# Interleaving a projection-and-routing stage with attention, and merging two expert stages, in a two-layer transformer kernel

**Profiler page.** One profiled execution on the slowest core, in us unless ns is written; L12 is line 12 of the kernel. 1 busy time (PEld: TensorE's weight loads), 2 busy tenths in 40 slices (PEclk: granted clock), 3 DMA queues, 4 the chain that ended last, 5 costly groups with the idle time before them and its releaser, 6 DMA issues. The chain is left out here.

```text
span 2039.3 us, 30951 instructions
## 1 busy us (share of the span) xinstructions
PE 1686.1 (83%) x7445; PEld 1014.7 (50%) x7446; DVE 1028.4 (50%) x2629; ACT 723.5 (35%) x1537; POOL 592.6 (29%) x703
## 2 busy tenths in 40 slices
PE   7996669767774867999999965534999999999998
PEld 4665536445552431333333334422666666666665
DVE  3555949823334767888888724532222222222222
ACT  2221135224442442777777731100222222222222
POOL 0001135257771101211221213442222333223322
PEclk9997579855556996999999976656999999999999
DMA  3004110056665997555666339960112221122111
GB/s 129 31 21 196 62 39 0 1 142 161 161 138 155 302 297 159 140 140 139 146 147 146 99 105 85 118 49 11 31 29 31 31 31 29 29 31 31 30 31 27
DMA packets 172467, 187.73 MB, mean 92 GB/s; under 512 B 32898, under 2 KB 146979, under 8 KB 171395
## 3 DMA queue, kind: packets, MB, share of 16 engines
q1 hardware_dynamic: 142946, 147.88, 30.0%
q0 software_dynamic: 28480, 38.89, 11.3%
q10 hardware_dynamic: 992, 0.40, 0.1%
HBM read 117.62 MB, written 67.86 MB: 91 GB/s over the span
## 5 line engine op out<-in xcount | busy, mean ns | idle before, releaser
L2302 PE MATMUL d_ps<-W,d_xT 128*128 x1136 | 368.7, 468 | 1.2 <-ACT d_xT L2354 1.2
L1683 DVE TENSOR_REDUCE t_nm<-t_ps 128x1 f32<-128x512 f32 x512 | 317.6, 683 | 56.0 <-PE t_ps L1564 55.9
L2393 DVE SCALAR_TENSOR_TENSOR d_a<-d_th,d_ps 128x352 f32<-128x352 f32 x142 | 74.1, 522 | 462.1 <-ACT d_th L2363 358.6
L1641 ACT ACTIVATE t_pr<-t_ps 128x512 f32<-128x512 f32 x512 | 265.0, 604 | 72.2 <-PE t_ps L1574 71.5
L2302 PEld LDWEIGHTS d_ps<-W,d_xT 128*128 128x128 f32 x1136 | 205.7, 191 | 116.0 <-issue 26.4
L1564 PE MATMUL t_ps<-t_ks,t_qs 96*128 96x512 bf16 x512 | 202.2, 398 | 25.3 <-DMA t_ks<-qk 20.3
L2341 PE MATMUL d_ps<-W,d_bT 128*128 (+1 forms) x852 | 213.8, 393 | 2.1 <-issue 0.8
L1574 PE MATMUL t_ps<-t_qs,t_ks 108*128 108x512 bf16 x512 | 193.0, 382 | 3.4 <-ACT t_pr L1641 2.9
L2256 POOL DMA_INDIRECT d_xg<-rows,d_idx x71 | 69.5, 979 | 415.7 <-DMA d_idx<-slots 354.6
L2341 PEld LDWEIGHTS d_ps<-W,d_bT 128*128 128x128 f32 (+1 forms) x852 | 150.2, 189 | 48.0 <-issue 31.7
L1583 PE MATMUL t_ps<-t_pr,t_va 128*32 128x512 f32 x1024 | 136.4, 605 | 0.1
(11 more groups left out here) (250 smaller groups left out, 2575.3 us busy)
## 6 DMA issues: line engine op xcount, KB each, us to landing
e_w<-in_w SPq DMA_DIRECT2D x128, 128.0 KB, 2.7
qk<-p_part SPq DMA_DIRECT2D x96, 128.0 KB, 3.1
acc<-b_zero SPq DMA_DIRECT2D x8, 1024.0 KB, 10.6
p_acc<-acc SPq DMA_DIRECT2D x16, 512.0 KB, 5.8
v_heads<-p_v SPq DMA_DIRECT2D x8, 1024.0 KB, 5.3
t_va<-v_heads SPq DMA_DIRECT2D x32, 256.0 KB, 5.0
t_qs<-qk SPq DMA_DIRECT2D x32, 192.0 KB, 3.2
t_ks<-qk SPq DMA_DIRECT2D x32, 192.0 KB, 3.8
```

What stands on the lines that cost most here:

```text
L1641: act.activation(pr[:, x % NPR, :], ps[:, NBANK + x % NBANK, :], ACT.Exp, scale=float(HD) ** -0.5)\
L1683: dve.tensor_reduce(nm[u][:, x:x + 1], ps[:, x % NBANK, :], AX.X, ALU.max, negate=True)\
L2302: last = pe.matmul(ps[:, HB + 2 * half + w, 0:HH], xT[u][:, d, :], m.W[:, bass.ds(off + ((w * DT + d) * H2 + half * HH), HH)], start=(d == ...
L2393: dve.scalar_tensor_tensor(a[:, half, :], th[:, half, :], 1.0, ps[:, HB + 2 * half, 0:HH], ALU.add, ALU.mult)\
```

**Old kernel.**

- time, median of 3 runs: 2037.5 us (2028.35 to 2040.34)
- the profiled execution: 2040.98 us, span 2039.3 us
- TensorE matmul / VectorE / ScalarE / GpSimd busy: 1686.1 / 1028.4 / 723.5 / 592.6 us

**Computes.**

```python
x = x + tanh(g_xattn[0]) * attn0(layernorm(x), ctx)     # 1 head of 256, causal
x = x + tanh(g_ffn[0])   * moe0(layernorm(x))           # 64 experts, top 6, capacity 96, plus a shared expert
x = x + tanh(g_xattn[1]) * attn1(layernorm(x), ctx)     # 16 heads of 16, then @ Wo.T
x = x + tanh(g_ffn[1])   * moe1(layernorm(x))           # 8 experts, top 2

def moe0(x):                       # sigmoid router, 6 of 64, at most 96 tokens per expert
    ...
    hmid = gelu(einsum('ech,ehf->ecf', xs, w1), approximate=True)     # F = 128
    y = einsum('ecf,efh->ech', hmid, w2)
    ...                            # times the pair weights, scatter-added by token
    shared = gelu(x @ sw1.T, approximate=True) @ sw2.T                # F = 512
    return out + shared

def moe1(x):                       # softmax router, top 2, weights normalised
    h = silu(einsum('td,ehd->teh', x, W1)) * einsum('td,ehd->teh', x, W3)
    return einsum('te,ted->td', cw, einsum('teh,edh->ted', h, W2))
```

**Patch.**

`shared_0` and `experts_0` become one block, `moe_0`: five batches of the shared expert come first, beside the search; the other three are cut into 24 pieces, one behind every second expert. The gelu is one activation. The experts' two hidden and two output banks become one each. `finish_1` goes into `attention_1`: the work of a batch is cut into 17 numbered pieces (`q`), issued one at a time, from three groups behind its last division on, between the steps of the groups of later batches. A group's result stays in SBUF instead of passing through DRAM. The probability scores get two PSUM banks instead of three, all pieces share one bank, and every buffer of the moved stage is single. The `q` and `k` buffers lie in the space of the last two experts' weights, which are therefore loaded behind the last probability scores.

```diff
+def moe_0(nc, m):
+    EARLY = 5
+    EVERY = 2
...
+        HB, SB, XB, MB, YB = 0, 2, 4, 6, 7
...
+        def late_piece(e):
+            if e % EVERY or e // EVERY >= 2 * CT * (B - EARLY):
+                return None
+            return EARLY + e // EVERY // (2 * CT), e // EVERY % (2 * CT)
...
+            def gather(e):                          # GpSimd
+                u = e % NB
+                if e >= NB:
+                    pool.wait_ge(y_out, e - NB + 1)
+                    apart(m, pool)
+                pool.indirect_dma_start(xg[u][:, :], None, m.rows[:, :],
+                                        bass.IndirectOffsetOnAxis(ap=m.slots0[:, e:e + 1], axis=0)).then_inc(x_in[u], 16)
...
+            for e in range(E0):                     # TensorE
+                if e + 2 < E0:
+                    rows(e + 2)
+                if e + 1 < E0:
+                    first_layer(e + 1)
+                second_layer(e)
+                if late_piece(e):
+                    n, piece = late_piece(e)
+                    if piece < FT:
+                        hidden(n, piece)
+                    else:
+                        second(n, piece - FT)
...
+                act.activation(ge[e % 2][:, :], ps[:, MB, 0:CAP], ACT.Gelu_apprx_tanh).then_inc(g_done, 1)
...
+            for r in range(ROUNDS):                 # VectorE
+                find(m.keyT[:, :], eight[r % 2][:, :], 2 * r)
+                dve.tensor_copy(cand[:, r * R8:(r + 1) * R8], eight[r % 2][:, :]).then_inc(kept, 1)
+                if r % 3 == 2:
+                    add_shared(r // 3)
+            dve.wait_ge(moved, 32)
+            for r in range(ROUNDS):
+                find(both[:, :], first[:, r * R8:(r + 1) * R8], 2 * ROUNDS + 2 * r)
+            slots()
+            for n in range(ROUNDS // 3, B):
+                add_shared(n)
```

```diff
 def attention_1(nc, m):
-    NBANK = 3
+    NBANK, NPB = 3, 2
...
+    W_LATE = 2
...
+        O, X, E = NBANK + NPB, NBANK + NPB + 1, NBANK + NPB + 2
...
+        def piece(s, n, done):
+            for back in (2, 1):
+                q = s + NB * CT * (back - 1) - 3 * CT
+                if q >= 0 and done[back]:
+                    yield q, n - back
...
+            def part(k, n, w, live, done):          # TensorE; the steps of before are left out
+                for b in range(CT):
...
+                    for q, batch in piece(CT * w + b, n, done):
+                        if q in (0, 1):
+                            att_turned(batch, q)
+                        elif q in (2, 3):
+                            projected(batch, q - 2)
+                        elif q in (7, 8):
+                            h_turned(batch, q - 7)
+                        elif q == 9:
+                            logits(batch)
+                        elif q == 14:
+                            places(batch)
...
+            def part(k, n, w, live, done):          # VectorE
+                for b in range(CT):
+                    for j in range(HG):
+                        if live[0]:
+                            maximum(k, w, b, j)
+                        if j == 1:
+                            for q, batch in piece(CT * w + b, n, done):
+                                if q == 3:
+                                    added(batch, 0)
+                                elif q == 4:
+                                    added(batch, 1)
+                                    statistics(batch, 0)
+                                elif q == 5:
+                                    statistics(batch, 1)
+                                    variances(batch)
+                                elif q in (6, 7):
+                                    normalised(batch, q - 6)
+                                elif q == 10:
+                                    shifted(batch)
+                                elif q == 12:
+                                    scores(batch)
...
+                                elif q == 16:
+                                    slotted(batch)
...
+                if isinstance(k, int) and k == GROUPS + 2:     # the DMA queue
+                    sp.wait_ge(z_done, STEPS * GROUPS)
+                    for e in range(E1 - W_LATE, E1):
+                        for p in range(4):
+                            weights(e, p)
...
 def flamingo_kernel(nc, ins, out):
-                shared_0(nc, m)
-                experts_0(nc, m)
+                moe_0(nc, m)
...
         attention_1(nc, m)
-        finish_1(nc, m)
         experts_1(nc, m)
```

More of the change, by code:

```diff
@@ L748, in _ @@
             sp.dma_start(both[:, CAP:2 * CAP], cand[E0:2 * E0, :]).then_inc(moved, 16)
+            for e in range(NB, E0):
+                weights(e)
         @block.gpsimd
@@ L766, in _ @@
+            for e in range(AHEAD):
+                gather(e)
+            for e in range(E0):
+                if e + AHEAD < E0:
+                    gather(e + AHEAD)
+                scatter(e)
+            for u in range(NB):
+                pool.wait_ge(added[u], 16 * (E0 // NB))
         @block.tensor
         def _(pe):
-            pe.wait_ge(w_in, 32)
-            def hidden(n):
-                for f in range(FT):
[L773 to L787, removed]
-                for t in range(CT):
[L790 to L794, removed]
@@ L796, in _, with hidden, second @@
-            hidden(0)
-            chunks(pe, body)
+            def hidden(n, f):
+                at_least(pe, sg_done, FT * n + f - 1)
+                for d in range(DT):
+                    last = pe.matmul(ps[:, HB + f % 2, :], sw1[:, d, f * P:(f + 1) * P], m.hT_all[:, d, n * S:(n + 1) * S],
+                                     start=(d == 0), stop=(d == DT - 1))
+                last.then_inc(sh_done, 1)
+            def second(n, t):
+                pe.wait_ge(sg_done, FT * (n + 1))
+                if n:
+                    pe.wait_ge(x_done, CT * (n - 1) + t // 2 * 2 + 2)
+                for f in range(FT):
+                    last = pe.matmul(ps[:, SB + t // 2, (t % 2) * D:(t % 2 + 1) * D], g[n % 2][:, f, t * P:(t + 1) * P], sw2[:, f, :],
+                                     start=(f == 0), stop=(f == FT - 1))
+                last.then_inc(sy_done, 1)
@@ new lines, in rows, with first_layer @@
+            def rows(e):
+                u, v = e % NB, e % 2
+                pe.wait_ge(x_in[u], 16 * (e // NB + 1))
+                at_least(pe, xT_out, e - 1)
+                for d in range(DT):
+                    last = pe.transpose(ps[:, XB + v, d * P:d * P + CAP], xg[u][:, d * P:(d + 1) * P], m.ident[0:CAP, 0:CAP])
+                last.then_inc(xT_done, 1)
+            def first_layer(e):
+                u, v = e % NB, e % 2
+                pe.wait_ge(w_in[u], 32 * (e // NB + 1))
+                pe.wait_ge(xT_out, e + 1)
+                at_least(pe, g_done, e)
+                for d in range(DT):
+                    last = pe.matmul(ps[:, MB, 0:CAP], w1[u][:, d, :], xgT[v][:, d, :], start=(d == 0), stop=(d == DT - 1))
+                last.then_inc(f_done, 1)
@@ new lines, in second_layer @@
+            def second_layer(e):
+                u, v = e % NB, e % 2
+                pe.wait_ge(g_done, e + 1)
+                at_least(pe, y_out, e)
+                pe.matmul(ps[0:CAP, YB, 0:D], ge[v][:, :], w2[u][:, :], start=True, stop=True).then_inc(y_done, 1)
+            pe.wait_ge(sw_in, 32)
+            for f in range(FT):
+                hidden(0, f)
+            for n in range(EARLY):
+                if n + 1 < EARLY:
+                    for f in range(FT):
+                        hidden(n + 1, f)
+                for t in range(CT):
+                    second(n, t)
@@ new lines, in _ @@
+            pe.wait_ge(found, 4 * ROUNDS)
+            pe.transpose(ps[0:CAP, XB, 0:E0], first[:, :], m.ident[0:E0, 0:E0]).then_inc(firstT, 1)
+            pe.wait_ge(tok_step, 2)
+            rows(0)
+            rows(1)
+            first_layer(0)
+            for e in range(E0):
+                if e + 2 < E0:
[9 more added lines that the diff above has]
+                        second(n, piece - FT)
@@ L799, in _, with shared_gelu @@
         @block.scalar
         def _(act):
[L801 to L814, removed]
+            def shared_gelu(n, f):
+                act.wait_ge(sh_done, FT * n + f + 1)
+                if f == 0:
+                    at_least(act, sy_done, CT * (n - 1))
+                act.activation(g[n % 2][:, f, :], ps[:, HB + f % 2, :], ACT.Gelu_apprx_tanh).then_inc(sg_done, 1)
@@ new lines, in weighted @@
+            def weighted(e):
+                u = e % NB
+                act.wait_ge(y_done, e + 1)
+                at_least(act, added[u], 16 * (e // NB))
+                act.activation(y[u][:, :], ps[0:CAP, YB, 0:D], ACT.Copy, scale=xg[u][:, D + e:D + e + 1]).then_inc(y_out, 1)
+            for n in range(EARLY):
+                for f in range(FT):
+                    shared_gelu(n, f)
+            rows_out(0)
+            rows_out(1)
+            gelu(0)
```

(201 more changed lines are left out.)

932 lines of the change are left out of this document (293 added, 639 removed).

**Effect.** New time over old: 0.9687, so faster.

The changed kernel takes 1970.62 us (median of 4 runs, 1968.24 to 1979.65), the kernel before 2035.71 us on the same chip: ratio 0.9687, 95% interval 0.9662 to 0.9713. The gain is 65 us, of 152 forecast.

A forecast was written before the change was run, and what follows sets the result against it. TensorE was taken to bound the second attention, waits the stage behind it, GpSimd's issues to floor the expert loop. Gains of 88 (attention and routing), 50 (searches) and 14 (expert loop) sum to 152, so 1885 us, range 1840 to 1930.

The forecast's parts named there:

- The second attention: Attention plus moved projection, normalising and routing of all batches but the last: 429 + 56 + 10, 495 us.
- the moved work: Projecting, normalising and routing moved into the second attention: TensorE's 88.5 us become about 56 at full clock.
- The 10 us: In the second attention: 10 us for in-order engines holding one another up and two probability-score banks instead of three.
- The last batch: Behind the second attention, uncovered: its chain, the eight scatters and the table, an estimated 47 us.
- The first layer's stage: First layer: searches and slots end about 90 us in, gaining about 50; expert loop 200 us, gaining 14 more.
- a floor for that pace: First layer's expert loop: GpSimd's two indirect issues with issue time around them set about 2.6 us, against 3.0 measured.
- The way to slower, 2065 us,: Expert loop at half clock, about 250 us; batch chains stall attention, +160 instead of +66; slower by over 1% 0.04.
- 6 us more and 14 less: In the slower case, against the kernel before: 6 us more in attention with the tail, 14 less in the first layer.
- a little more stall: In the slower case: a little more stall on either side, attention or first layer, ends at about 2065 us.
- one of waits between engines: Projecting, normalising and routing stage behind the second attention: bound by waits, TensorE working 88.5 of 201.0 us, VectorE 83.4.

**Why the prediction was wrong.**

The direction was right and the size was not: 1885 us were forecast, a gain of 152, and the kernel took 1970.62, a gain of 65. Most of the gain came from the first layer, whose stage fell from 354 to 302 us: its experts begin 94 us into the stage, where they began after 139.5, and their loop takes 208 us instead of 214. The main cause of the missing 87 us is the second layer's slot scatters, the 64 indirect DMAs that the change moves from a stage of waits into the attention: each writes 128 token numbers of 4 bytes into a slot list in DRAM whose neighbouring entries lie 4 bytes apart. While they run, other transfers of the core are late: two of an expert's three weight loads, of 704 and 640 KB, landed in 13.4 us, and in under 6 with the scatters left out. With the same writes put 512 bytes apart, in an array of their own that nothing reads, the kernel took 1925.35 us, 51 us less than the change by the ratios.

- **The second attention, forecast at 495 us: 429 of before, 56 for the moved work, and 10 for engines holding one another up and for two score banks instead of three.** This step failed; the stretch took 549 us. The moved work was sized rightly. Without scatters the attention took 514 us, 85 more than before; 28 of that shows already in groups that carry no moved work but have one bank less (13.19 us against 12.3 on the mean, 32 groups), which leaves 57 for the moved work where 56 was forecast. The 10 us was mis-sized: the lost bank alone added 34 us to the kernel before. Busy sums cannot show it: they count work, and this is a wait of up to 1 us, for a bank to be emptied, before about half of the steps of the probability scores. And a term was missing, put at nothing: 35 us (549 less 514) of slow transfers while the scatters run. With the scatters kept and their entries apart, the attention took 514.5 us too.
- **The last batch, which nothing covers, forecast at 47 us.** 63.5 us were measured, 49.9 with the scatters' entries apart and 39.5 with no scatters at all. The chain and the issue of the scatters were sized nearly rightly; their landing was not. The last batch's scatters wait 14.95 us for those before them, and 1.34 us when the entries lie apart.
- **The first layer's stage, forecast at 90 us up to the first expert and 200 for the 64 experts.** The first gather came 94 us into the stage and the rest took 208, so 302 against 290: 12 us of the missing gain. GpSimd's pace was 2.97 us per expert (1.44 us for a scatter-add, 0.93 for a gather and two gaps of 0.3), not 2.9, and the end of the stage took the rest. The prediction called 2.6 us a floor for that pace; the trace of before gives 2.85 (126.0 us of issues and 25.2 of issue gaps over 53 experts), as there is a gap behind each of the two. The index copies and the five-step gelu that leave the loop bought little, because GpSimd set the pace on both sides of the change (3.0 us per expert before, 2.97 after): in the whole stage it waited for ScalarE's result only 8 us.
- **The way to slower, 2065 us,** by an expert loop at half clock and by each batch's chain stalling the attention in full, did not occur: the granted clock of the expert loop rose from 0.50 to 0.83 (368 to 560 us), the attention's was 0.94, and the pieces of the moved stage cost about 9 us per batch where they meet no scatters (62.0 less four groups of 13.19). Its sum was also short: 2037.5 with 6 us more and 14 less is about 2030, and no run shows the 35 us up to 2065 that were called a little more stall.

In sum 51 us (packed scatters), 18 us (the bank's 28 less the 10 given) and 12 us (first layer) are 81 of the 87 us.

Two theories fell on the way. TensorE waited for one transfer above all in the attention, 35.2 us for the small one that spreads the row maxima; it looked like a queue, as the spread stood behind scatters. Issued from ScalarE's queue it was still late (23.3 us of wait) and the kernel took 1991.3 us, in part because ScalarE's issue of it made a group without moved work 1 us longer. Issued ahead of the scatters, the wait fell to 5.1 us and the kernel gained only 10 us by the ratios, as other transfers became late in its place. A named wait says which transfer was late, not what made it late.

The trace of before held a sign, though no proof. In its routing stage, where the same scatters ran, transfers of 512 and 528 KB took 11.8 to 19.7 us to land:

```profile
rows<-f_row SPq DMA_DIRECT2D x8, 528.0 KB, 19.7
f_att<-att SPq DMA_DIRECT2D x8, 512.0 KB, 11.8
f_xc<-out SPq DMA_DIRECT2D x8, 512.0 KB, 13.9
```

In its attention the larger loads of 640 and 704 KB took 5.1 to 5.2 us. The prediction took that stage for one of waits between engines, and moved only its engine time.

**What to carry to other kernels.**

Before moving a stage under another, compare how long transfers of like size take to land in each: where one stage's transfers land two or three times later than elsewhere, as in the routing stage here, find out why before moving it. Where many small indirect writes go to neighbouring addresses, try spreading the destinations; here that was worth 51 us of 1971, though a kernel that also reads the spread list was not tried. A transfer's issue is work of the engine that issues it: moved to ScalarE, a small one made an attention group without other added work 1 us longer (14.21 against 13.19). A buffer taken from a pipelined pair of engines is priced by running the old kernel with that buffer taken away, not from busy sums.

**What was not expected of the hardware.**

- In these runs 4-byte indirect writes disturbed other transfers only where their destinations were packed. With 64 scatters of 128 elements, 4 bytes apart, one 704 KB load of each expert landed in 13.5 us; 512 bytes apart, in 5.6 us; with none, in 5.4 us. Elements of 512 bytes gave 5.4 us. The Trainium skill, DMA: Bandwidth & Descriptors, Specifications, gives 512 bytes as the least transfer for line rate, with a read-modify-write below it. By that alone the writes that lie apart would cost like the packed ones; the runs (1925.35 and 1970.62 us) say that the size by itself was not what cost here.
- What makes packed writes slow, and whether a distance under 512 bytes would do, stays open: one distance was tried, and in an array of its own.
- Without the scatters at all the kernel was at 0.938 of the time before, with the entries apart at 0.9435: 51 of the scatters' 62 us are their destinations, and about 11 come with scatters of either kind. Of these 10.4 lie behind the last division (49.9 against 39.5), where the last batch's eight issues, 0.97 us and a gap of 0.3 each, make 10.
